# Routing of a mixture of experts moved into the graph convolution ahead of it, on one Trainium2 core

**Trace summary.** The page is one execution under the profiler, slowest core; times in us unless marked ns, Lnnn a source line. Parts: engine busy times, 40 slices in busy tenths (PEclk is TensorE's granted clock), DMA queues, the critical chain, the costliest instruction groups (busy, mean ns, idle before and its releaser), DMA issues. The chain is left out here.

```text
span 1164.6 us, 13091 instructions
## 1 busy us (share of the span) xinstructions
PE 806.1 (69%) x3429; PEld 575.6 (49%) x3430; DVE 565.6 (49%) x1233; ACT 216.1 (19%) x456; POOL 474.6 (41%) x428
## 2 busy tenths in 40 slices
PE   3533456505777787876778795498999985059994
PEld 2432456503545555554674342245666765049971
DVE  7865344406888787872845232642332334212222
ACT  3341221101122222213321000012111211002210
POOL 1777777757877777774404002103000000710000
PEclk9756565556998998886557898698999975579997
DMA  9222223336555554524502793407100046853302
GB/s 225 83 102 101 106 104 106 108 103 162 153 142 138 139 143 122 141 56 166 234 1 83 207 358 90 144 1 275 51 1 1 1 182 257 265 154 106 99 19 88
DMA packets 75199, 145.98 MB, mean 125 GB/s; under 512 B 17701, under 2 KB 43159, under 8 KB 72477
## 3 DMA queue, kind: packets, MB, share of 16 engines
q1 hardware_dynamic: 47289, 90.31, 23.6%
q0 software_dynamic: 22656, 44.21, 12.4%
q10 hardware_dynamic: 5172, 10.57, 3.0%
HBM read 94.97 MB, written 50.04 MB: 125 GB/s over the span
## 5 line engine op out<-in xcount | busy, mean ns | idle before, releaser
L183 POOL DMA_INDIRECT work<-hv_dram,we x176 | 206.9, 1176 | 62.1 <-issue 53.3
L177 POOL DMA_INDIRECT rec_dram<-we,posI x168 | 172.0, 1024 | 77.9 <-issue 41.8
L500 PE MATMUL PS<-we 128*125 128x500 bf16 x528 | 136.4, 370 | 70.4 <-DVE we L422 37.9
L504 PE MATMUL PS<-we 128*125 128x257 f32 x352 | 117.8, 419 | 24.5 <-DVE we L435 23.2
L500 PEld LDWEIGHTS PS<-we 128*125 128x125 bf16 x528 | 78.2, 150 | 113.1 <-DVE we L422 47.1
L469 PE MATMUL PS<-work 128*128 128x128 f32 x336 | 72.9, 396 | 60.1 <-DVE work L317 49.6
L1105 PE MATMUL PS<-hs,conv_Ac 125*125 125x512 f32 x400 | 101.7, 406 | 3.3 <-ACT conv_Ac L1218 2.8
L469 PEld LDWEIGHTS PS<-work 128*128 128x128 f32 x336 | 67.9, 301 | 70.7 <-DVE work L317 56.6
L422 DVE TENSOR_SCALAR we<-iota_h,we 128x1250 bf16<-128x1250 f16 x176 | 92.5, 588 | 0.0
L1105 PEld LDWEIGHTS PS<-hs,conv_Ac 125*125 125x125 f32 x400 | 75.3, 191 | 23.5 <-issue 3.5
L504 PEld LDWEIGHTS PS<-we 128*125 128x125 f32 x352 | 58.1, 207 | 47.4 <-issue 32.1
(11 more groups left out here) (333 smaller groups left out, 1294.6 us busy)
## 6 DMA issues: line engine op xcount, KB each, us to landing
we<-rec_dram SPq DMA_DIRECT2D x176, 130.0 KB
we<-expert_w_d SPq DMA_DIRECT2D x16, 1024.0 KB, 12.6
xb<-zt SPq DMA_DIRECT2D x1, 9216.0 KB, 26.8
mix_xbs<-xb SPq DMA_DIRECT2D x36, 256.0 KB, 2.6
xb<-zt SPq DMA_DIRECT2D x1, 3072.0 KB, 11.2
sw_ebr<-expert_b_d SPq DMA_DIRECT2D x16, 192.0 KB, 4.7
XH<-xb ACTq DMA_DIRECT2D x16, 192.0 KB, 5.6
yb<-sw_ybs ACTq DMA_DIRECT2D x16, 192.0 KB, 5.1
```

The lines of the kernel that those rows point to most:

```text
L177: pool.indirect_dma_start(out=rec_dram, out_offset=bass.IndirectOffsetOnAxis(ap=posI[:, k:k + 1], axis=0), in_=pl[:, g % 4, j, :], in_offs ...
L183: pool.indirect_dma_start(out=G[:, g % RG, j, :], out_offset=None, in_=hv_dram, in_offset=bass.IndirectOffsetOnAxis(ap=rec[:, g % RG, j, R ...
L500: pe.matmul(PS[0:TN, q3, 0:n3], oB[:, g % 4, j, 0:TN], oD[:, g % 2, j, 500 * q3:500 * q3 + n3], start=False, stop=True, skip_group_check=True)
L504: pe.matmul(PS[0:TN, 2, 250:507], oF[:, g % 4, j, :], M[:, g % 2, j, :], start=False, stop=True, skip_group_check=True).then_inc(S["agg_mm ...
```

**Timings so far.**

| | before |
|---|---|
| time, median of 3 runs | 1168.68 us (1167.86 to 1173.92) |
| profiled execution | 1166.34 us, span 1164.6 us |
| PE, DVE, ACT, POOL busy | 69%, 49%, 19%, 41% of the span |
| second aggregation | 893 to 946 us |
| `project` | 947 to 978 us |
| routing and scatter | 978.5 to 1031 us |
| jobs, `w2`, output | 1031 us to the end |

**Task.**

```python
# x: 1250 nodes x 512, 21250 edges
x = x + L0_gnn(layernorm(x)); x = x + L0_ffn(layernorm(x))     # not touched
h = relu(gcn_conv(layernorm(x), W1, b1)); x = x + gcn_conv(h, W2, b2)
# L1_ffn on layernorm(x)
gate_logits = xn @ gate_weight.T                    # 16 experts
top_vals, top_idx = top_k(gate_logits, 2); routing_w = softmax(top_vals)
h = silu(einsum('td,efd->tef', xn, w1))             # F = 256
h_sum = einsum('tef,te->ef', h, mask); h_mean = h_sum / maximum(counts, 1)
y_mean = einsum('ef,edf->ed', h_mean, w2)
x = x + einsum('tk,tkd->td', routing_w, y_mean[top_idx])
```

**Modification.**

`convolve` ends after the first aggregation and the second projection. A new `blend` holds the second aggregation, and works on the norm, the turning, the logits, and the choice of experts beside it: norm and logits per tile, the choice and the placing in three batches of 4, 4 and 2 tiles. An expert no longer owns one stretch of pages: each batch takes the pages that it needs from a common pool, and `owners` works out which expert owns each page. The scatter of a batch starts when its places are known. `w1` comes in two halves, one at the start of `blend` and one into the memory of the adjacency matrix, and `w2` is loaded from ScalarE's queue once the jobs run. The ten transposes of the routing weights and their three copies now end `blend` instead of starting the job block. `project` is no longer called for this layer.

```diff
+BATCHES = ((0, 4), (4, 8), (8, 10))
...
-                sums(0)
-                chosen(NT - 1)
-                sums(1)
-                pe.wait_ge(S["hx_ok"], 2)
-                out(0)
-                out(1)
-                for t in range(2, NT):
-                    sums(t)
-                    out(t)
-
...
+def blend(nc, P, st, A, Ac, X, PS, hs2, hx, rx, dis, wide, gate, gate_in, w1_loads, w1_in, xb):
+
+    S, sel = st.S, P["sel"]
...
+            sp.dma_start(gw[:, :, :], gate).then_inc(gate_in, 16)
+            sp.dma_start(*w1_loads[0]).then_inc(w1_in, 16)
+            sp.wait_ge(S["a_ok"], 2 * NT)
+            sp.dma_start(*w1_loads[1]).then_inc(w1_in, 16)
...
+            pool.wait_ge(P["zeros1"], 16)
+            for b, (t0, t1) in enumerate(BATCHES):
+                pool.wait_ge(S["to_ok"], b + 1)
+                for t in range(t0, t1):
+                    for k in range(2):
+                        pool.indirect_dma_start(out=xb, out_offset=bass.IndirectOffsetOnAxis(ap=dsti[:, k, t:t + 1], axis=0), in_=XH[:, t, :], in_offset=None).then_inc(S["sent"], 16)
+            pool.wait_ge(S["sent"], 32 * NT)
...
+            def normal(t):
+                act.wait_ge(S["nm_ok"], t + 1)
+                act.activation(XH[:, t, :], X[:, t, :], ACT.Identity, bias=nm[:, t:t + 1], scale=rs[:, t:t + 1]).then_inc(S["xh_ok"], 1)
+
+            def turned(t):
+                act.wait_ge(S["xT_ok"], t + 1)
+                if t >= 2:
+                    act.wait_ge(S["lg_mm"], t - 1)
+                act.activation(xs[:, 512 * (t % 2):512 * (t % 2) + KC * TN], PS[:, 2 + t % 2, 0:KC * TN], ACT.Copy).then_inc(S["xs_ok"], 1)
+
+            for t in range(NT):
+                act.wait_ge(S["var_ok"], t + 1)
+                act.activation(rs[:, t:t + 1], rt[:, t:t + 1], ACT.Sqrt).then_inc(S["std_ok"], 1)
+                if t >= 1:
+                    turned(t - 1)
+                normal(t)
+                if t + 2 < NT:
+                    act.wait_ge(S["agg_mm"], NT + t + 1)
+                    act.activation(Ac[:, t % 2, :, :], A[:, :, (t + 2) * TN:(t + 3) * TN], ACT.Copy).then_inc(S["a_ok"], 1)
+            turned(NT - 1)
+            act.wait_ge(S["sub_ok"], 1)
...
+            def logits(t):
+                pe.wait_ge(S["xs_ok"], t + 1)
+                if t >= 1:
+                    pe.wait_ge(S["lg_ok"], t)
+                for c in range(KC):
+                    ins = pe.matmul(PS[0:TN, 4, 0:NX], xs[:, 512 * (t % 2) + c * TN:512 * (t % 2) + (c + 1) * TN], gw[:, c, :], start=(c == 0), stop=(c == KC - 1))
+                ins.then_inc(S["lg_mm"], 1)
+
+            def counts(b):
+                t0, t1 = BATCHES[b]
+                m = t1 - t0
+                pe.wait_ge(S["oh_ok"], b + 1)
+                pe.matmul(PS[:, 5, 0:(m + 1) * NX], P["before"][0:TN, :], both[:, t0 + b:t1 + b + 1, :].rearrange("p t e -> p (t e)"), start=True, stop=True)
+                for i in range(1, m + 1):
+                    ins = pe.matmul(PS[:, 5, i * NX:(m + 1) * NX], P["ones"][0:TN, :], both[:, t0 + b + i - 1:t0 + b + i, :].broadcast_to([TN, m + 1 - i, NX]), start=False, stop=True, skip_group_check=True)
+                ins.then_inc(S["cum_mm"], 1)
+
+            def sums(t):
+                pe.wait_ge(S["a_ok"], NT + t + 1)
+                if t >= 2:
+                    pe.wait_ge(S["x_ok"], t - 1)
+                near(t % 2, range(0, NT // 2))
+                if t >= 2:
+                    logits(t - 2)
+                near(t % 2, range(NT // 2, NT)).then_inc(S["agg_mm"], 1)
+
+            near(0, range(0, NT - 1))
+            pe.wait_ge(S["lo_ok"], NT)
+            near(0, range(NT - 1, NT)).then_inc(S["agg_mm"], 1)
+            for a in range(2):
+                ins = pe.matmul(PS[0:NS, 6 + a, :], sel[:, NT - 1, :], hs2[:, a, NT - 1, :], start=False, stop=True)
+            ins.then_inc(S["sel_mm"], 1)
+            sums(1)
+            pe.wait_ge(S["hx_ok"], 2)
+            rest(0)
+            rest(1)
+            pe.wait_ge(gate_in, 16)
+            turn(0)
+            for t in range(2, NT):
+                sums(t)
+                rest(t)
+                if t == 6:
+                    counts(0)
+                turn(t - 1)
+            logits(NT - 2)
+            turn(NT - 1)
+            counts(1)
+            logits(NT - 1)
+            counts(2)
+            pe.wait_ge(S["bw_ok"], 1)
+            for t in range(NT):
+                ins = pe.transpose(PS[:, 5 + t // 4, (t % 4) * TN:(t % 4 + 1) * TN], bw[:, t, :, :].rearrange("p j i -> p (j i)"), P["ident"][0:TN, 0:TN])
+            ins.then_inc(S["rT"], 1)
...
+            def moments(t):
+                dve.wait_ge(S["o_mm"], t + 1)
+                dve.scalar_tensor_tensor(out=X[:, t, :], in0=PS[0:TN, t % 2, :], scalar=dis[:, t:t + 1], in1=X[:, t, :], op0=ALU.mult, op1=ALU.add).then_inc(S["x_ok"], 1)
+                dve.wait_ge(S["x_ok"], t + 1)
+                step(dve.bn_stats(P["stats"][:, t, :], X[:, t, :]))
+                step(dve.bn_aggr(mv[:, t, :], P["stats"][:, t, :]))
+                dve.tensor_scalar(rt[:, t:t + 1], mv[:, t, 1:2], 1e-5, None, ALU.add).then_inc(S["var_ok"], 1)
+
+            def scales(t):
+                a, v = rs[:, t:t + 1], rt[:, t:t + 1]
+                dve.wait_ge(S["std_ok"], t + 1)
+                step(dve.reciprocal(a, a))
+                step(dve.scalar_tensor_tensor(out=v, in0=v, scalar=a, in1=a, op0=ALU.mult, op1=ALU.mult))
+                step(dve.tensor_scalar(v, v, -0.5, 1.5, ALU.mult, ALU.add))
+                step(dve.tensor_tensor(a, a, v, ALU.mult))
+                dve.scalar_tensor_tensor(out=nm[:, t:t + 1], in0=mv[:, t, 0:1], scalar=-1.0, in1=a, op0=ALU.mult, op1=ALU.mult).then_inc(S["nm_ok"], 1)
+
+            def taken(t):
+                dve.wait_ge(S["lg_mm"], t + 1)
+                dve.tensor_copy(lg[:, t, :], PS[0:TN, 4, 0:NX]).then_inc(S["lg_ok"], 1)
...
+            def choose(b):
+                t0, t1 = BATCHES[b]
...
+                dve.tensor_tensor(both[:, t0 + b:t1 + b, :], oh[:, 0, at, :], oh[:, 1, at, :], ALU.add).then_inc(S["oh_ok"], 1)
...
+            def place(b):
+                dve.wait_ge(S["cum_mm"], b + 1)
+                step.mark(dve.tensor_tensor(row(c1), PS[:, 5, m * NX:(m + 1) * NX], row(c0), ALU.add))
+                step(dve.tensor_tensor(r[:, 0, 0:m, :], PS[0:TN, 5, 0:m * NX].rearrange("p (t e) -> p t e", e=NX), every(c0), ALU.add))
...
+                step(dve.tensor_tensor(cand[:, :, 0:m, :], oh[:, :, at, :], r[:, 0:1, 0:m, :].broadcast_to([TN, 2, m, NX]), ALU.mult))
+                step(dve.tensor_reduce(out=dst[:, :, at], in_=cand[:, :, 0:m, :], axis=AX.X, op=ALU.add))
+                dve.tensor_copy(dsti[:, :, at], dst[:, :, at]).then_inc(S["to_ok"], 1)
...
+            def owners(b):
+                step(dve.tensor_tensor(onej[:, :, :], jc[:, :].rearrange("p (j a) -> p j a", a=1).broadcast_to([128, JOBS, NX]),
+                                       ends[:, b:b + 1, :].broadcast_to([128, JOBS, NX]), ALU.is_ge))
+                step(dve.tensor_reduce(out=jx[:, b, :], in_=onej[:, :, :], axis=AX.X, op=ALU.add))
+
+            dve.wait_ge(S["b_ok"], 1)
+            dve.wait_ge(S["made"], 7)
+            for t in range(NT):
+                moments(t)
+                scales(t)
+                if t >= 2:
+                    taken(t - 2)
+                if t == 5:
+                    choose(0)
+                if t == 6:
+                    place(0)
+                if t == 7:
+                    owners(0)
+            choose(1)
+            taken(NT - 2)
+            place(1)
+            taken(NT - 1)
+            choose(2)
+            place(2)
+            owners(1)
+            owners(2)
+            step(dve.tensor_tensor(jx[:, 0, :], jx[:, 0, :], jx[:, 1, :], ALU.add))
+            step(dve.tensor_tensor(jx[:, 0, :], jx[:, 0, :], jx[:, 2, :], ALU.add))
...
+            dve.wait_ge(S["rT"], 1)
+            dve.wait_ge(S["lg_mm"], NT)
+            for q, n in enumerate((500, 500, 250)):
+                dve.tensor_copy(xs[:, 500 * q:500 * q + n], PS[:, 5 + q, 0:n]).then_inc(S["rT_ok"], 1)
...
-                for t in range(NT):
-                    ins = pe.transpose(PS[:, 5 + t // 4, (t % 4) * TN:(t % 4 + 1) * TN], bw[:, t, :, :].rearrange("p j i -> p (j i)"), P["ident"][0:TN, 0:TN])
-                ins.then_inc(S["rT"], 1)
-                pe.wait_ge(w1_in, 16)
+                pe.wait_ge(w1_in, 32)
...
-                        ins = pe.matmul(PS[:, 2 + q, 0:H1], xbT[:, q, c * 128:(c + 1) * 128], w1[:, ds(e, 1), c, :].rearrange("p a n -> p (a n)"), start=(c == 0), stop=(c == KC - 1))
+                        ins = pe.matmul(PS[:, 2 + q, 0:H1], xbT[:, q, c * 128:(c + 1) * 128], w1[c // 2][:, ds(e, 1), c % 2, :].rearrange("p a n -> p (a n)"), start=(c == 0), stop=(c == KC - 1))
...
+                act.wait_ge(S["xT"], JU + 2)
+                act.dma_start(w2[:, :, :, :], w2t).then_inc(S["w2_in"], 16)
...
```

(220 more changed lines are left out.)

51 lines of the change are left out of this document (16 added, 35 removed).

**Forecast.** A chain of norm, logits, small VectorE steps and scatters, not TensorE, was taken to bound the stretch before the jobs. Jobs starting near 1006 instead of 1031 us save 25.5 us, less 1 us for w2: 1144 us, between 1133 and 1156.

**Outcome.** The edit saved 0.97% of the run time.

The kernel took 1157.99 us (median of 4 runs, 1154.75 to 1158.37) against 1169.01 us before (4 runs): a ratio of 0.9903, 95% interval 0.9879 to 0.9927. It is faster, by 11 us where 24.7 us were forecast, and 2 us above the stated range.

The account below looks back on a forecast made before the run.

Parts of the forecast that it names:

- The step that failed: Job block: the jobs stay as they are, with 1 us given back for the later w2 load.
- the ways to the other side: Jobs: w2's load takes 37 us at 229 GB/s, starves page loads, about 1175 us; slower by over 0.5%: 0.03.
- The routing behind the aggregation: Tile 9's norm, batches 1 and 2: places near 982 and 990 us, last scatter 998.5, jobs near 1006 instead of 1031.
- The aggregation: Second aggregation: eight tiles at 7.3 us instead of 5.12, 7 us lost besides, ending near 970 us instead of 946.
- turning and logits: TensorE work added to each tile of the second aggregation, an estimated 1.1 us.
- a wait on VectorE: Second aggregation: logits of tile t-2 wait for the norm chain of tile t-1, an estimated 1.1 us more per tile.

**Why the forecast had the direction right and the size wrong.**

The forecast was 1144 us, between 1133 and 1156, against 1168.68 before; the kernel took 1157.99 us, against 1169.01. A gain was rightly forecast, less than half of its size came.

**The main cause of the size.** Moving the routing beside the aggregation brought the jobs forward by 20.8 us (first matmul at 1010.59 us instead of 1031.43). Loading `w2` beside the jobs took more than half of that back: the stretch from that matmul to the end went from 133.2 to 145.4 us. With the same 8 MiB at the same point, but in packets of 2 KB instead of 64 KB (58 KB on average over all 144 packets), it fell to 134.8 us and the kernel to 1143.02 us (ratio to the kernel before 0.9776, 0.9744 to 0.9807; the change as it stands has 0.9903, 0.9879 to 0.9927). With 15 of 16 experts' `w2` not loaded the kernel took 1146.14 us, the same within the intervals. So 10.6 of the 12.2 us are neither the bytes nor anything else in the job block, but the large packets between which the 2 KB rows of the pages (128 rows, the input of one job) have to queue: the six page loads issued behind `w2` took 13.9 to 24.6 us and landed just behind it, against a median of 5.8 us with small packets, and TensorE was idle for 9.1 us on the first of them. Whether the kernel before, whose `w2` load ran beside the scatter, would gain from small packets as well was not run.

The Trainium skill, in "DMA: Bandwidth & Descriptors", section "Queues, rings and completion order", says that each DMA engine takes turns between the queues that have work and drains a whole packet of one before it switches to the next. The trace of the changed kernel agrees: from 1020 to 1035 us 96 packets of `w2` went with 94 packets of the pages, 6.29 MB against 0.19. With 2 KB packets the counts are not equal (1128 against 440 from 1026 to 1034 us, 2.31 against 0.79 MB); how often packets of a page were waiting there is not shown.

**The step that failed.** The prediction let the jobs stay as they are and gave back 1 us for the later `w2` load. It put the starving of the page loads only among the ways to the other side, with a load of 37 us at the 229 GB/s of another stage. The cost of the job block was 12.2 us, of which 10.6 us went with the small packets; the load itself was faster than in that way, 24.5 us. The six buffers for pages hide 6 jobs of 2.56 us, about 15 us, of these 24.5 us. The part that they do not hide, 9.1 us, is the wait seen. After it one job lasted 4.82 us instead of 2.56, because the clock granted to TensorE had fallen while it idled:

```profile
core 0: us, PE busy (x) PEld busy (x) DVE busy (x) ACT busy (x) POOL busy (x), PEclk, DMA share, GB/s
1031.50:1040.20 8.70, 0.00 (x0) 0.00 (x0) 0.00 (x0) 0.00 (x0) 0.00 (x0) 0.67 0.87 359
1040.30:1043.00 2.70, 2.68 (x8) 2.18 (x9) 0.69 (x1) 0.00 (x0) 0.00 (x0) 0.50 0.56 176
1043.00:1045.00 2.00, 2.00 (x8) 1.61 (x8) 0.00 (x0) 0.00 (x0) 0.00 (x0) 0.58 0.30 103
1045.00:1048.00 3.00, 3.00 (x22) 2.79 (x22) 0.69 (x1) 2.05 (x3) 0.00 (x0) 1.00 0.25 79
```

In this windows view of the changed kernel (PEclk, the third figure from the end, is the granted clock) TensorE has nothing to do for 8.7 us, starts again at 0.50, the lower level of 1.2 GHz, and has full speed back from 1045 us on. The wait of 9.1 us, the slow job's 2.3 us, and 0.75 us by which the first job was slower than in the kernel before, also at the lower clock, make up the 12.2 us. With the small packets the first two go, and the first job was another 0.8 us slower; together that is 10.6 us less.

**The routing behind the aggregation: the chain right, its length 4.6 us too short.** This is the second term that was mis-sized. The jobs were forecast from 1006 us and began at 1010.59; 0.6 us of this was there when the aggregation ended. The places of the second batch were known at 983.6 us (forecast 982), those of the third at 992.5 (990), the last scatter started at 1000.25 (998.5), and it took another 10.3 us until the jobs began, where 7 to 9 had been allowed (7.5 in the sum) and the kernel before showed 8.9. The last transfer took 7.9 us from issue to landing, against 6.8 before.

**The aggregation: the total right, in part by luck.** It was to end near 970 us with 7.3 us per tile, of which 1.1 us for turning and logits and 1.1 us for a wait on VectorE; it ended at 970.61, and most tiles took 7.32 us against 5.12. That part of this was VectorE's order of work is shown: with the copy of the logits ahead of the norm chain a tile took 6.62 us and the kernel 1151.31 us. So the wait was worth 0.7 us, and turning and logits with what they break up cost 1.5: the two errors of 0.4 us cancelled.

**Where the gain lies.** With the choice, the placing and the scatter in one batch behind the aggregation, and all else as in the change, the jobs began at 1033.62 us and the kernel took 1177.98 us, slower than before (ratio 1.0073, 1.0049 to 1.0098). The three batches are worth some 20 us (1177.98 against 1157.99); norm and logits per tile alone came out 7.8 us behind the kernel before (1170.23 us on that chip), with a job block of 144.7 us. That block was 11.5 us longer than before, much as in the change, and without this the kernel would have been ahead by an estimated 3.7 us (11.5 less 7.8). So little is gained without the batches: the stage that norm and logits were moved into grew, by 22.4 us in the change.

**What to carry to other kernels.**

When a bulk load is moved beside a loop that streams small rows, look at the size of its packets as well as at its bytes: here one load with 64 KB contiguous per partition held up all six page loads issued behind it until it had landed, and a layout with pieces as small as those of the stream let them through in a median of 5.8 us. Work that is moved beside a busy stage is not free when it brings a chain of short dependent steps: put what the busy engine waits for ahead of that chain. Price such a move by the earlier start of the next stage and, apart from it, by what the next stage now has to share.

**What the runs showed of the hardware that was not expected.**

The large packets moved more per second than the small ones (418 against 364 GB/s with the pages, from issue to landing of `w2`), and `w2` landed sooner (24.5 against 33.6 us), yet the kernel was 15 us slower with them (1157.99 against 1143.02 us): here the total rate of the DMA engines did not tell what the waiting transfer got.

The part ahead of the change did not take a fixed time: in five profiled executions of the changed kernel and its variants the closing matmuls of the first aggregation's last tile started between 882.43 and 886.95 us, so that differences of a few microseconds between two profiled executions have to be read from the stretch concerned and not from the span.
